# New first banks and orders, maxima pieces on VectorE, and two pairs of exponentials ahead of the last maxima

**Trace summary.** How to read it: one execution, slowest core, us unless ns; L and a number is a source line. 1 busy time by engine, 2 the same in 40 slices (tenths; PEclk the granted TensorE clock), 3 DMA queues, 4 the chain that set the end, 5 groups by cost and what they waited for, 6 DMA issues and landing times.

```text
span 365.0 us, 9759 instructions
## 1 busy us (share of the span) xinstructions
PE 340.9 (93%) x4062; PEld 297.9 (82%) x4062; DVE 281.5 (77%) x662; ACT 223.1 (61%) x262; POOL 100.9 (28%) x124
## 2 busy tenths in 40 slices
PE   8399999999988999999999999999999899999891
PEld 5289999844446677689999999999899899899891
DVE  2988989898888899995534322466989998979986
ACT  4999899399998899870000000017999546899300
POOL 8435492641332000000000000122116640116622
PEclk9869999999999999999999999999999999999996
DMA  8999910000000000000000000000000000000000
GB/s 144 106 149 106 107 16 2 3 1 2 0 3 0 2 3 2 0 2 4 2 3 4 2 2 2 4 2 2 0 2 3 2 3 0 2 3 2 16 16 29
DMA packets 5835, 6.81 MB, mean 19 GB/s; under 512 B 416, under 2 KB 5280, under 8 KB 5792
## 3 DMA queue, kind: packets, MB, share of 16 engines
q0 software_dynamic: 4352, 4.20, 12.4%
q1 hardware_dynamic: 1296, 1.73, 1.4%
q10 hardware_dynamic: 144, 0.26, 0.2%
HBM read 18.24 MB, written 0.52 MB: 51 GB/s over the span
## 4 chain that ended last, share of the span: by engine, by line
PE 58%; DVE 18%; ACT 11%; issue 7%; POOL 6%; POOLq 0%; ACTq 0%; DVEq 0%
PE psum L1842 23%; PE psum L1614 16%; PE psum L1818 8%; ACT prob L555 5%; ACT prob L644 4%; PE psum L1851 3%; PE psum L1850 3%; DVE prob L1079 3%; POOL prob L441 3%; DVE prob L1097 2%; DVE prob L947 2%; DVE prob L1110 2%; POOL rstd L409 1%; PE psum L1488 1%; PE psum L1531 1%
## 5 line engine op out<-in xcount | busy, mean ns | idle before, releaser
L1614 PE MATMUL psum<-prob 128*128 128x195 bf16 x1536 | 143.3, 252 | 9.1 <-DVE prob L450 5.9
L1614 PEld LDWEIGHTS psum<-prob 128*128 128x128 fp8e4 x1536 | 136.3, 97 | 12.6 <-issue 6.3
L555 ACT ACTIVATE prob<-r_row,sd 128x1024 int8<-128x1024 f32 x96 | 101.5, 1137 | 0.2
L1842 PE MATMUL psum<-val,prob 128*128 128x128 f16 x1536 | 87.4, 219 | 0.0
L1842 PEld LDWEIGHTS psum<-val,prob 128*128 128x128 f16 x1536 | 86.6, 97 | 0.1
L507 ACT ACTIVATE xT<-psum 128x256 f32<-128x256 f32 x12 | 4.5, 378 | 83.3 <-PE psum L1517 83.3
L407 POOL TENSOR_SCALAR v<-mv 128x4 f32<-128x4 f32 (+1 forms) x13 | 5.6, 432 | 164.7 <-DVE mv L857 164.7
L1850 PE MATMUL psum<-adj,hide 128*128 128x512 fp8e4 x128 | 48.6, 380 | 1.5 <-ACT xT L656 0.6
L1851 PE MATMUL psum<-r_row 72*128 72x512 bf16 (+1 forms) x128 | 48.6, 380 | 0.0
L441 POOL TENSOR_TENSOR prob<-adj,prob 128x512 int32<-128x512 int32 x24 | 33.1, 1384 | 45.8 <-DVE prob L1079 45.8
L1079 DVE TENSOR_TENSOR prob<-prob,adj 128x512 int32<-128x512 int32 x48 | 37.9, 794 | 7.2 <-ACT prob L555 6.5
(11 more groups left out here) (123 smaller groups left out, 379.8 us busy)
## 6 DMA issues: line engine op xcount, KB each, us to landing
adj<-adj_t POOLq DMA_DIRECT2D x16, 256.0 KB, 22.0
x<-x_rows SPq DMA_DIRECT2D x1, 512.0 KB, 7.1
out_rows<-x SPq DMA_DIRECT2D x3, 128.0 KB, 1.8
wts<-weights SPq DMA_DIRECT2D x1, 278.0 KB, 4.5
xT<-x_turned ACTq DMA_DIRECT2D x1, 256.0 KB, 3.2
xT<-x_turned SPq DMA_DIRECT2D x1, 256.0 KB, 3.4
wts<-weights SPq DMA_DIRECT2D x1, 131.0 KB, 3.1
out_rows<-x SPq DMA_DIRECT2D x2, 64.0 KB, 1.7
```

The source lines that it names most:

```text
L555: act.activation(signs[:, gs, jt, :], r_row[:, gs, :], ACT.Sign, bias=sd[:, al, jt, 1:2]).then_inc(signs_ready, 1)
L1614: last = pe.matmul(pair_sums(n)[:, t, m, :], mask[m][:, g, jt, i * PART:(i + 1) * PART], upper[al][:, jt, m].rearrange("p k f -> p (k f)") ...
L1842: last = pe.matmul(product_sums(k, q), prob16[:, g, jt, a, q * PART:(q + 1) * PART], val16[:, (n + 1) % 2, jt, 0:HALF], start=(q == 0 and ...
```

**Old kernel.**

| | before |
|---|---|
| median time (3 runs) | 367.82 us (366.62 to 368.14) |
| the profiled execution's own time | 366.85 us |
| its span in the profile | 365.0 us |
| TensorE matmul busy | 340.9 us (93%) |
| VectorE busy | 281.5 us (77%) |
| ScalarE busy | 223.1 us (61%) |
| GpSimd busy | 100.9 us (28%) |
| granted TensorE clock, mean | 0.978 |

**Computes.**

```python
# layers 0, 2, 3 (slope 0.2, 0.2, 0.01)
Wh = x @ W
e = (Wh @ a_src)[:, None] + (Wh @ a_dst)[None, :]
e = leaky_relu(e, slope)
attention = softmax(where(adj > 0, e, NEG), axis=1)
out = elu(attention @ Wh)
# layer 1
h = unit_rows(x - mean(x))
k, q = h @ w_k, h @ w_q
a = adj * softmax(k @ q.T / sqrt(8))
a = a / a.sum(-1)
a2 = a @ a;  a4 = a2 @ a2
out = (a + a2 / 2 + a4 / 6) @ h
# after every layer
x = layernorm(x + out)
```

**Patch.** Four things change. In the first layer the PSUM banks of the row spreads, the first `x @ W` and the small columns are assigned anew, with the waits that go with them, and TensorE runs seven warming matmuls instead of four before the first unit. The orders of the first and second layers are written anew on TensorE, VectorE and ScalarE, and a little on GpSimd. The pieces of the maxima of groups 2 and 3 are made by VectorE instead of GpSimd. And `MIXED = 2` puts the score pairs 0 and 1 for the exponentials in front of the maximum pairs 30 and 31, with their exponentials. The third and the fourth layer's own orders stay.

The diff, cut to its core:

```diff
         def wh(al, g):
-            bank = (MISC, TR, SRC, 3)[g] if al == 0 else MISC
+            bank = (MISC, TR, WH, SRC)[g] if al == 0 else MISC
         def first_row_bank(g):
-            return psum[:, (WH, 0, 1, WH)[g], :]
+            return psum[:, g % 2, :]
         def later_columns(al):
-            return psum[:, WH, 2 * al:2 * al + 2]
+            return psum[:, MISC, 400 + 2 * al:400 + 2 * al + 2]
+        MAX_BY_DVE = (2, 3)
+        def parts_before(g):
+            return sum((m in MAX_BY_DVE) == (g in MAX_BY_DVE) for m in range(g))
-        def max_parts_pool(pool, g):
+        def max_parts(engine, g, step):
...
-            max_parts_pool(pool, 2)
-            max_parts_pool(pool, 3)
...
-        MIXED = 0
+        MIXED = 2
 ScalarE, first layer
             first_scales_act(act)
-            signs_act(act, 0, 1, 4)
             spread_act(act, 0, 2)
             spread_act(act, 0, 3)
-            signs_act(act, 0, 4, 13)
+            signs_act(act, 0, 1, 13)
 ScalarE, second layer
-            for n in range(27, 32):
-                max_act(act, n)
+            max_act(act, 28)
             turned_max_act(act, 1)
+            max_act(act, 29)
             exp_pair_act(act, 0)
+            max_act(act, 30)
+            exp_pair_act(act, 1)
+            max_act(act, 31)
+            part_pair_act(act, 1)
+            exp_pair_act(act, 2)
+            exp_pair_act(act, 3)
             turned_max_act(act, 2)
-            exp_pair_act(act, 1)
-            exp_pair_act(act, 2)
-            part_pair_act(act, 1)
-            exp_pair_act(act, 3)
...
 VectorE, first layer
             masks_dve(dve, 0, 0, 1)
+            values_in_pieces(dve, 0, 0, 0)
             second_dve(dve, 0, 0, 1)
-            values_in_pieces(dve, 0, 0, 0)
-            hide_dve(dve, 0)
             values_in_pieces(dve, 0, 0, 1)
             values_in_pieces(dve, 0, 1, 0)
+            last_piece(dve, 0, 0)
             values_in_pieces(dve, 0, 2, 0)
             values_in_pieces(dve, 0, 3, 0)
-            masks_dve(dve, 0, 1, 3)
-            second_dve(dve, 0, 1, 3)
-            last_piece(dve, 0, 0)
-            masks_dve(dve, 0, 3, 4)
-            hide_dve(dve, 2)
-            second_dve(dve, 0, 3, 4)
             later_weights_dve(dve)
             values_in_pieces(dve, 0, 1, 1)
             values_in_pieces(dve, 0, 2, 1)
             last_piece(dve, 0, 1)
+            values_in_pieces(dve, 0, 3, 1)
             bounds_dve(dve)
             last_piece(dve, 0, 2)
-            values_in_pieces(dve, 0, 3, 1)
-            masks_dve(dve, 0, 4, 5)
+            masks_dve(dve, 0, 1, 2)
             last_piece(dve, 0, 3)
-            second_dve(dve, 0, 4, 5)
+            second_dve(dve, 0, 1, 2)
...
 VectorE, second layer
             turned_max_dve(dve, 2)
+            lower_max_dve(dve, 2)
             max_dve(dve, 28)
-            lower_max_dve(dve, 2)
-            for n in range(29, 32):
-                max_dve(dve, n)
+            max_parts(dve, 2, m_step_dve)
+            max_dve(dve, 29)
+            part_pair_dve(dve, 0)
+            rest_pair_dve(dve, 0)
+            max_dve(dve, 30)
+            max_dve(dve, 31)
             join_max_dve(dve, 3)
-            part_pair_dve(dve, 0)
+            rest_pair_dve(dve, 1)
+            part_pair_dve(dve, 2)
             turned_max_dve(dve, 3)
-            rest_pair_dve(dve, 0)
+            rest_pair_dve(dve, 2)
             lower_max_dve(dve, 3)
+            max_parts(dve, 3, m_step_dve)
...
 TensorE
         def unit_pe(pe, al, pairs, jp):
-                        pe.wait_ge((row_ready, scaled_ready, scaled_ready)[p], (3, NG, NG - 1)[p])
+                        pe.wait_ge((row_ready, dmax_ready, scaled_ready)[p], (NG, 1, NG)[p])
...
-            stay_warm_pe(pe, 4)
-            unit_pe(pe, 0, (1,), 0)
             later_wa_pe(pe)
-            unit_pe(pe, 0, (2, 0), 0)
+            stay_warm_pe(pe, 7)
+            unit_pe(pe, 0, (0, 1, 2), 0)
             wnorm_pe(pe)
-            unit_pe(pe, 0, (1, 0), 1)
+            unit_pe(pe, 0, (1, 2, 0), 1)
...
             turn_max_stack_pe(pe, 1)
+            pair_scores_pe(pe, 0)
             max_pe(pe, 30)
-            max_pe(pe, 31)
-            pair_scores_pe(pe, 0)
             pair_scores_pe(pe, 1)
             turn_max_stack_pe(pe, 2)
-            turn_max_pe(pe, 3)
+            max_pe(pe, 31)
+            first_product_pe(pe, 0)
             pair_scores_pe(pe, 2)
             pair_scores_pe(pe, 3)
-            first_product_pe(pe, 0)
+            turn_max_pe(pe, 3)
             pair_scores_pe(pe, 4)
+            first_product_pe(pe, 1)
+            pair_scores_pe(pe, 5)
+            pair_scores_pe(pe, 6)
+            first_product_pe(pe, 2)
             turn_max_stack_pe(pe, 3)
```

More of the change, by code:

```diff
@@ L260, in graph_layers @@
         m_step = sem("m_step")
+        m_step_dve = sem("m_step_dve")
         mT_done = sem("mT_done")
@@ L420, in bounds_pool @@
                 shifts(pool, al)
-        def max_parts_pool(pool, g):
-            rows = tiles(g)
-            pool.wait_ge(mx_up, g + 1)
+        def max_parts(engine, g, step):
+            rows, first = tiles(g), 5 * parts_before(g)
+            engine.wait_ge(mx_up, g + 1)
             for a in range(3):
                 if a:
-                    pool.wait_ge(m_step, 5 * g + 2 * a)
-                pool.tensor_copy(k_stack[:, rows, STACK + a], mx[:, a, rows]).then_inc(m_step, 1)
+                    engine.wait_ge(step, first + 2 * a)
+                engine.tensor_copy(k_stack[:, rows, STACK + a], mx[:, a, rows]).then_inc(step, 1)
                 if a < 2:
-                    pool.wait_ge(m_step, 5 * g + 2 * a + 1)
-                    pool.tensor_tensor(mx[:, a + 1, rows], mx[:, a, rows], k_stack[:, rows, STACK + a],
-                                       ALU.subtract).then_inc(m_step, 1)
+                    engine.wait_ge(step, first + 2 * a + 1)
+                    engine.tensor_tensor(mx[:, a + 1, rows], mx[:, a, rows], k_stack[:, rows, STACK + a],
+                                         ALU.subtract).then_inc(step, 1)
         def masks_pool(pool, al, first, end):
@@ L789, in _ @@
             keys_act(act, 1)
+            stack_act(act, 1)
             turned_act(act, turn_at("h", 2), 2)
-            stack_act(act, 1)
+            max_act(act, 1)
             keys_act(act, 2)
-            for n in range(1, 4):
-                max_act(act, n)
+            max_act(act, 2)
             exp_act(act, 0, 3)
+            max_act(act, 3)
+            max_act(act, 4)
             stack_act(act, 2)
-            for n in range(4, 10):
+            for n in range(5, 10):
                 max_act(act, n)
@@ L805, in _ @@
             stack_act(act, 3)
-            for n in range(16, 27):
+            for n in range(16, 28):
                 max_act(act, n)
             turned_max_act(act, 0)
-            for n in range(27, 32):
-                max_act(act, n)
+            max_act(act, 28)
             turned_max_act(act, 1)
+            max_act(act, 29)
             exp_pair_act(act, 0)
+            max_act(act, 30)
[4 more added lines that the diff above has]
+            exp_pair_act(act, 3)
             turned_max_act(act, 2)
-            exp_pair_act(act, 1)
-            exp_pair_act(act, 2)
-            part_pair_act(act, 1)
-            exp_pair_act(act, 3)
+            exp_pair_act(act, 4)
             part_pair_act(act, 3)
+            exp_pair_act(act, 5)
+            part_pair_act(act, 5)
             turned_max_act(act, 3)
-            for n in range(4, 10, 2):
+            for n in range(6, 10, 2):
                 exp_pair_act(act, n)
@@ L823, in _ @@
                 part_pair_act(act, n + 1)
-            for n in range(10, 22, 4):
+            for n in range(10, 13):
                 exp_pair_act(act, n)
[L826 to L832, removed]
+            part_pair_act(act, 11)
+            exp_pair_act(act, 13)
+            exp_pair_act(act, 14)
+            part_pair_act(act, 13)
+            for n in range(15, 19, 2):
                 exp_pair_act(act, n)
@@ L835, in _ @@
                 exp_pair_act(act, n + 1)
+            for n in range(19, 31, 4):
+                exp_pair_act(act, n)
+                exp_pair_act(act, n + 1)
+                part_pair_act(act, n)
                 exp_pair_act(act, n + 2)
+                part_pair_act(act, n + 2)
                 exp_pair_act(act, n + 3)
-                part_pair_act(act, n + 2)
             exp_pair_act(act, 31)
@@ L1349, in _ @@
+            second_dve(dve, 0, 2, 4)
+            masks_dve(dve, 0, 4, 6)
+            second_dve(dve, 0, 4, 6)
+            masks_dve(dve, 0, 6, 8)
+            hide_dve(dve, 0)
+            hide_dve(dve, 2)
+            hide_dve(dve, 4)
             second_dve(dve, 0, 6, 8)
-            masks_dve(dve, 0, 8, 9)
-            hide_dve(dve, 4)
             hide_dve(dve, 6)
-            masks_dve(dve, 0, 9, 10)
+            masks_dve(dve, 0, 8, 10)
             pair_dve(dve, 0, 0)
```

(236 more changed lines are left out.)

45 lines of the change are left out of this document (15 added, 30 removed).

**Predicted.** TensorE was taken to bound the kernel where the change acts, except at the first layer's start and the passage from maxima to exponentials. 367.8 - 1.5 (start) - 1.5 (passage) = 364.8 us, 8 times in 10 between 361.8 and 367.8 us.

**After the run.** Faster: a run takes 0.6% less time than it did.

| | before | after |
|---|---|---|
| median (9 runs each) | 367.76 us (366.62 to 368.44) | 365.36 us (365.07 to 365.73) |
| ratio, 95% interval | | 0.994 (0.9928 to 0.9952) |
| the profiled execution's own time | 366.85 us | 365.29 us |
| its span | 365.0 us | 363.5 us |
| TensorE matmul busy | 340.9 us | 342.3 us |

The change gains 0.6%, or 2.4 us between the medians. The two profiled executions differ by 1.6 us only (366.85 and 365.29), as that of before is one of its faster ones.

The account below looks back on a forecast made before the run.

Parts of the forecast that it names:

- the first masked products begin some 4 us earlier, then wait for the second unit's mask until about 21 us: First layer's start: first product ready near 14.3 us instead of 18.13; unit 1 waits until about 21 us.
- "I count 1.5 us in all" for the start: First layer's start: some 23 more matmuls done near 23.5 us, worth 2 us, counted as 1.5 us gained.
- the clock of 0.61 will not be cured: From 18 to 27 us: TensorE's clock of 0.61 of full speed stays, as the wait only moves.
- "I count 1.5 us of the gaps' 2.2" in the passage: Maxima to second-layer exponentials: 1.5 us gained from TensorE's gaps of 0.59 and 1.57 us; pieces on VectorE take perhaps 2 us.
- the two earlier pairs of exponentials gain nothing: In the maxima: the two earlier exponentials fill ScalarE, busy 17.88 of 18 us; their work stays, so no gain.

**Why the prediction was nearly right.**

It said 364.8 us, as 1.5 us from the start of the first layer and 1.5 us from the passage between maxima and exponentials. Measured were 365.36 us against 367.76: inside its range of 361.8 to 367.8 us, which was wide enough to hold no gain at all. A gain of 3.0 us was forecast and one of 2.4 us measured, with the two terms sized wrongly in opposite directions: the start was counted far too high and the passage too low. That the sum came out near is in part luck.

**Main cause.** TensorE no longer starves in the passage from the maxima to the exponentials. The five small operations that make the last group's pieces take 1.00 us on VectorE instead of 3.55 us on GpSimd, and other work stands in TensorE's order where it would wait. Its idle time from 104 to 112 us fell from 3.06 to 1.05 us, and the time from the first maximum scores behind the first layer to the second layer's later products fell by 1.74 us, from 94.99 to 93.25 us. The old first layer with the new passage took 365.42 us, 0.53% under the kernel before (interval 0.38% to 0.67%), nearly all of the whole change's 0.6%. The medians of before and after differ by 2.4 us; what they differ by beyond the 1.74 us, no trace shows.

**Step: the first masked products begin some 4 us earlier, then wait for the second unit's mask until about 21 us; right.** They began at 14.72 us instead of 18.13, and the wait ended at 20.52 us. By 24 us 46 matmuls were done against 26, 20 more, where 23 more had been reckoned near 23.5 us.

**Step: "I count 1.5 us in all" for the start; wrong.** The lead was counted where it arises, not followed to the end of its layer. In the two traces it is all but gone at 46 us (279 matmuls against 276), and the maxima begin at 71.11 us against 70.95. With the new first layer alone the kernel took 367.07 us, ratio 0.9989 (0.9979 to 1.0): 0.2% at most, some 0.8 us. It was not the low clock that barred the gain: with eleven warming matmuls in the gap before the second unit the granted clock stayed at 1.00 (2.4 GHz) from 14 to 30 us, 28 more matmuls were done by 28 us, and still the maxima began only 0.24 us earlier and the time was 365.44 us. It was VectorE. The chain of waits of the kernel after leads from the adjacency loads, in flight until 33.28 us, through 12.5 us that are nearly all VectorE's masks, reads and row work, up to its read of the fourth finished output pair, which releases TensorE at 45.88 us; when that read was put ahead of two overwrites of adjacency units, TensorE was 0.65 us earlier there and level again at 71 us (71.09), and the time was 365.2 us.

What the new first layer does give is slack, that is waits of TensorE which a late start or a late clock can use up before anything behind them moves. In the three traces with the old first layer the first masked product began at 18.13, 18.48 and 19.16 us, the granted clock from 24 to 27 us was 0.84, 0.66 and 0.50, and the maxima began at 70.95, 71.50 and 72.40 us. Of the 1.45 us between the first and the last of these, 1.03 us was the later first product, and 0.42 us came behind it, under the lower clock. In the five traces with the new first layer the second unit began at 20.19 to 20.93 us and the clock was 0.58 to 1.00, and all have the maxima begin between 70.87 and 71.14 us.

Executions of the kernel before spread from 366.62 to 368.44 us, those of the kernel after from 365.07 to 365.73. That the slack is why the spread shrank is argued from these traces and not shown: the late executions of the kernel before were not profiled, five of the six executions with the old first layer and the new passage lie within 365.02 to 365.46 us, and those with the new first layer and the pieces back on GpSimd spread from 367.98 to 371.17 us.

**Step: the clock of 0.61 will not be cured; right.** It was 0.62 from 18 to 27 us. TensorE's clock fell to half (1.2 GHz) between 19.5 and 20.0 us, after it had stood idle since 17.7 us.

**Step: "I count 1.5 us of the gaps' 2.2" in the passage; too small.** The gaps were 3.06 us from 104 to 112 us: one of 0.89 us at 104.4 us, in which TensorE waited for group 2's pieces, was left out. And the pieces took 1.00 us on VectorE, not 2. The old first layer with the new passage gained 0.53%, or 2.0 us between medians; the traces give the passage 1.74 us.

**Step: the two earlier pairs of exponentials gain nothing; doubtful.** It looked at ScalarE's work, which indeed stays, and not at what TensorE has to do meanwhile. With the pieces on VectorE in the old order the kernel took 366.13 us (ratio 0.9974), and TensorE then waited 1.22 us for the join of the last maxima. The new order filled that place, with the scores and the first product of the early pairs among other work, and gave another 0.27% by the ratios and 0.55 us by the traces. How much of that the two early pairs give by themselves stays open, as no run has them apart. The order alone is no gain: with the pieces back on GpSimd the kernel took 369.83 us, 0.6% above the kernel before. In its profiled execution, the fastest with 367.98 us, TensorE waited 2.67 us for the pieces; what the slower ones lost beyond that no trace shows.

**Why GpSimd was so slow with five tiny operations.** On GpSimd a piece of 128 x 4 took 0.20 us alone and 1.06 to 1.27 us while VectorE ran a subtraction with both operands in SBUF; two such collisions already stood in the trace of before (1.13 and 1.07 us at 109.49 and 110.68 us), and with the new order there were three in a chain of 4.5 us. Beside shorter two-operand instructions of VectorE a piece took less: 0.61 us beside one of 0.69 us, and 0.40 us beside one of 0.42 us. The Trainium skill, page "SBUF — State Buffer", section "Who interferes with whom", says that a VectorE instruction with two SBUF inputs contends with a GpSimd instruction that reads SBUF, that the lock on the shared ports is exclusive, and that issue order decides who blocks. By that rule a piece issued just behind a subtraction would be held until the subtraction, 1.22 us long, is over, and the traces agree: the three long pieces of the new order each end 0.07 us after a subtraction does.

**What to carry to other kernels.**

Follow a lead at the start of a stage to the end of that stage before it is counted: where another engine's chain, here VectorE's behind the loads, ends just behind TensorE, the lead becomes a wait, and its only worth is as slack against a late start or a late clock. Tiny operations on a path that is waited for belong on the engine that can run them back to back, and on GpSimd they must be priced at the length of the two-operand VectorE operations beside them, not at their own. An order that issues work ahead and a shorter chain may be worth less one without the other: here the shorter chain alone gave half of the passage's gain or somewhat more, and the order alone a loss. Price them together.

**What the runs showed of the hardware.**

Five dependent operations on 128 x 4 elements took 1.00 us on VectorE, 3.55 us on GpSimd in the kernel before and 4.5 us on GpSimd in the new order beside VectorE's large subtractions. And one first layer ran at a granted clock of 0.84 in one execution, 0.66 in another and 0.50 in a third over the same three microseconds (24 to 27 us), and its first masked product began at 18.13, 18.48 and 19.16 us. In the new first layer eleven matmuls put into the gap held the clock at 1.00.
